# A decoder on one core: rotary turning inside a causal attention, half by half, with the second norm on another engine

### Which function is being tuned?

```python
# x and context are cut to 16 sequences of 64 tokens; x: [1024, 128]
x = _layernorm(x + cross_attention(x, ctx))          # L1_xattn: q from x, k and v from ctx
# L1_ffn, its first part; h goes on to a router and eight experts
def _attention(x, wq, wk, wv, wo):                   # called as h = x + _attention(_rmsnorm(x, g1), ...)
    q, k, v = (heads(x @ w) for w in (wq, wk, wv))
    q = q * cos + _rotate_half(q) * sin
    k = k * cos + _rotate_half(k) * sin
    scores = jnp.einsum('bhqd,bhkd->bhqk', q, k) * scale
    scores = jnp.where(causal, -jnp.inf, scores)
    attn = jax.nn.softmax(scores, axis=-1)
    out = jnp.einsum('bhqk,bhkd->bhqd', attn, v)
    return out.transpose(0, 2, 1, 3).reshape(B, S, EMBED) @ wo
```

### Which lines change?

- `small_qkv(..., rotated=...)` is no longer called. `attend` gets `rotary`: it makes K and Q of half 0, then K and Q of half 1, and turns them itself, with the features of half 1 transposed after the first products. For half 1, VectorE makes the two products with cosine and sine, and GpSimd adds them.
- The queries of half 1 of the cross attention are made inside it (`late`), and the norm before it transposes half 0 alone and has no filler products.
- The norm into `X` goes from VectorE to ScalarE, as `rstd * x + offset` with `offset = -mean * rstd`, and runs inside the next attention.
- Six filler products (`warm`) stand behind the cross attention's last projection.
- In each of the four calls of `attend`, the exponentials of a tile are two instructions of 512 elements a row in place of one of 1,024, and the transposes of a tile wait for their half.

```diff
...
 
 def attend(nc, ch, q_ready, k_ready, v_ready=None, values=None, causal=False, zero_keys=0, v_bias=None, loads=(),
            spread_ready=None, wo=None, total=None, add=None, add_row=None, feat=None, feat_bias=None, feat_product=None,
-           outs=(), featT=None, gain=None, shift=None, eps=1e-5, rms=False, second_eps=None, late=None, spread=None):
+           outs=(), featT=None, gain=None, shift=None, eps=1e-5, rms=False, second_eps=None, late=None, spread=None,
+           rotary=None, leave_half=False, warm=0, add_second=None, add_ready=None):
...
+        (rot_done, rot_read, rot_mixed, rot_added, rot_turned, rot_feat) = stage_semaphores(
+            nc, ch, "rot_done", "rot_read", "rot_mixed", "rot_added", "rot_turned", "rot_feat") if rotary is not None else (None,) * 6
+        second_applied, offset_done = stage_semaphores(nc, ch, "second_applied", "offset_done") if len(outs) > 1 \
+            else (None, None)
+        offset = sb("offset", [NT]) if len(outs) > 1 else None
...
+        ROT = ((1, 0, 2), (0, 0, 4), (1, 1, 2), (0, 1, 4))
+        QK = (QT, KT)
+
...
             half_ready(pool, spread_ready, 1)
+            def add_turned(n):
+                m, half, _bank = ROT[n]
+                pool.wait_ge(rot_read, 2 * n + 2)
+                pool.tensor_tensor(QK[m][:, cols(half)], QK[m][:, cols(half)],
+                                   ch["A"][:, TH * m:TH * (m + 1), :].rearrange("p t d -> p (t d)"), ALU.add).then_inc(rot_added, 1)
+
             for t in range(0 if spread is None else 2, NT):
-                if t % TH == 0:
+                if rotary is not None and t == 0:
+                    pool.wait_ge(rot_mixed, 1)
+                elif rotary is not None and t == TH:
+                    pool.wait_ge(rot_added, 1)
+                elif t % TH == 0:
                     half_ready(pool, k_ready, t // TH)
                 if t >= 2:
                     pool.wait_ge(scores_done, t - 1)
                 spread_keys(pool, ch, t).then_inc(keys_spread, 1)
+                if rotary is not None and t in (1, 2):
+                    add_turned(t + 1)
             if add_row is not None:
                 pool.wait_ge(arrived, 16 * len(loads))
                 for half in range(2):
...
             def exponentials(t):
                 s = t % 2
                 act.wait_ge(centred, t + 1)
-                act.activation(Pr[:, s, :, :], Pr[:, s, :, :], ACT.Exp, scale=-scale if zero_keys else scale)\
-                    .then_inc(exp_done, 1)
+                for m in range(2):
+                    act.activation(Pr[:, s, 8 * m:8 * m + 8, :], Pr[:, s, 8 * m:8 * m + 8, :], ACT.Exp,
+                                   scale=-scale if zero_keys else scale).then_inc(exp_done, 1)
                 if zero_keys:
                     if t >= 2:
                         act.wait_ge(sum_pad, t - 1)
...
                 act.wait_ge(late_done, 1)
                 act.activation(QT[:, cols(1)], psum[:, 5, :], ACT.Copy).then_inc(late_kept, 1)
 
+            if rotary is not None:
+                act.wait_ge(rot_turned, 1)
+                act.activation(rotary[2][:, cols(1)], psum[:, 7, :], ACT.Identity, scale=par[:, rotary[6]:rotary[6] + 1])\
+                    .then_inc(rot_feat, 1)
+            if add_second is not None:
+                add_second(act)
             if late is not None:
                 act.wait_ge(late_turned, 1)
                 act.activation(late[2][:, cols(1)], psum[:, 5, :], ACT.Copy).then_inc(late_feat, 1)
+                if values is None:
+                    keep_late()
             if values is not None:
                 keep_values(0)
             for t in range(NT + 2):
                 if t < NT:
                     exponentials(t)
-                if t == 0 and late is not None:
+                if t == 0 and late is not None and values is not None:
                     keep_late()
                 if t == 0 and values is not None:
                     keep_values(1)
...
                                    bias=par[:, feat_bias:feat_bias + 1]).then_inc(feat_kept, 1)
                 act.wait_ge(feat_kept, 2)
             if featT is not None:
-                for half in range(2):
+                for half in range(1 if leave_half else 2):
                     act.wait_ge(x_turned, half + 1)
                     act.activation(featT[:, cols(half)], psum[:, 4 + half, :], ACT.Identity,
                                    scale=par[:, gain:gain + 1] if gain is not None else 1.0,
                                    bias=par[:, shift:shift + 1] if shift is not None else 0.0).then_inc(x_kept, 1)
-                act.wait_ge(x_kept, 2)
+                act.wait_ge(x_kept, 1 if leave_half else 2)
+
+        def apply_second(act):
+            act.wait_ge(root_done, 2)
+            act.wait_ge(offset_done, 2)
+            for t in range(NT):
+                act.activation(outs[1][:, t, :], total[:, t, :], ACT.Identity, scale=rstd[:, 1, t:t + 1],
+                               bias=offset[:, t:t + 1]).then_inc(second_applied, 1)
 
         @block.vector
         def _(dve):
+            def mix(n):
+                m, half, bank = ROT[n]
+                x = by_place(QK[m][:, cols(half)])
+                r = by_place(psum[:, bank + 1, :] if half == 0 else
+                             ch["A"][:, TH * m:TH * (m + 1), :].rearrange("p t d -> p (t d)"))
+                cos, sin = (ch[w][:, :].unsqueeze(1).to_broadcast([P, NT, S]) for w in ("cos", "sin"))
+                dve.wait_ge(rot_done, 2 * n + 1)
+                dve.tensor_tensor(x, by_place(psum[:, bank, :]), cos, ALU.mult).then_inc(rot_read, 1)
+                dve.wait_ge(rot_done, 2 * n + 2)
+                dve.tensor_tensor(r, by_place(psum[:, bank + 1, :]), sin, ALU.mult).then_inc(rot_read, 1)
+                if half == 0:
+                    dve.wait_ge(rot_read, 2 * n + 2)
+                    dve.tensor_tensor(x, x, r, ALU.add).then_inc(rot_mixed, 1)
+
             def scores_of(s):
                 return psum[:, 2 * s:2 * s + 2, :].rearrange("p a (h k) -> p (a h) k", k=S)
 
...
                 dve.wait_ge(proj_done, g + 1)
                 if add_row is not None:
                     dve.wait_ge(row_added, 1 + tiles[0] // TH)
+                if add_ready is not None:
+                    dve.wait_ge(*add_ready)
                 dve.tensor_tensor(total[:, span, :],
                                   psum[:, g, 0:n * P].rearrange("p (t d) -> p t d", d=D),
                                   (add if add_row is None else total)[:, span, :], ALU.add).then_inc(added, 1)
...
                         dve.tensor_scalar(outs[n][:, t, :], total[:, t, :], mv[:, t, 0:1], rstd[:, n, t:t + 1],
                                           ALU.subtract, ALU.mult).then_inc(done, 1)
 
+            if rotary is not None:
+                for n in range(3):
+                    mix(n)
             centre(0)
+            if rotary is not None:
+                mix(3)
             for t in range(NT + 1):
                 if t + 1 < NT:
                     centre(t + 1)
...
             apply(0, 1, applied)
             if len(outs) > 1:
                 for half in range(2):
-                    apply(1, half, second_applied)
-                dve.wait_ge(second_applied, NT)
+                    tiles = slice(half * TH, (half + 1) * TH)
+                    dve.scalar_tensor_tensor(out=offset[:, tiles], in0=mv[:, tiles, 0], scalar=-1.0, in1=rstd[:, 1, tiles],
+                                             op0=ALU.mult, op1=ALU.mult).then_inc(offset_done, 1)
             dve.wait_ge(applied, NT)
 
         @block.tensor
         def _(pe):
             def scores(t):
                 s = t % 2
-                if t == 0 or late is None:
+                if rotary is not None:
+                    if t == 1:
+                        pe.wait_ge(rot_read, 6)
+                    elif t == TH:
+                        pe.wait_ge(rot_added, 2)
+                elif t == 0 or late is None:
                     half_ready(pe, q_ready, min(t, 1))
                 elif t == TH:
                     pe.wait_ge(late_kept, 1)
-                if t == 1:
+                if t == 1 and rotary is None:
                     half_ready(pe, k_ready, 1)
                 if t >= 2:
                     pe.wait_ge(centred, t - 1)
...
                         pe.matmul(psum[:, 2 * s + r, :], ch["identb"][:, :],
                                   ch["causal"][:, :].unsqueeze(1).to_broadcast([P, 8, S]), start=True, stop=False)
                 pe.wait_ge(keys_spread, t + 1)
+                if rotary is not None and t == 0:
+                    pe.wait_ge(rot_mixed, 2)
                 for r in range(2):
                     for b in range(2):
                         feats, keys = slice(64 * r, 64 * r + 64), slice(64 * b, 64 * b + 64)
...
 
             def turn(t):
                 s = t % 2
-                pe.wait_ge(exp_done, t + 1)
```

(61 more changed lines are left out.)

### What does the profiler show before the change?

How to read it: one execution, slowest core, us unless ns; L and a number is a source line. 1 busy time by engine, 2 the same in 40 slices (tenths; PEclk the granted TensorE clock), 3 DMA queues, 4 the chain that set the end, 5 groups by cost and what they waited for, 6 DMA issues and landing times. The chain is left out here.

```text
span 488.1 us, 10731 instructions
## 1 busy us (share of the span) xinstructions
PE 416.2 (85%) x4186; PEld 287.2 (59%) x4186; DVE 345.9 (71%) x752; ACT 287.9 (59%) x502; POOL 185.6 (38%) x150
## 2 busy tenths in 40 slices
PE   2999789988947677989997879789969999999991
PEld 1466325565634554777776546535648788888880
DVE  3487598667977973557446579798877977777764
ACT  1787586638837654776765468417745566666630
POOL 5652285444313602273411363244312034444411
PEclk9999999999987787999999999999996999999996
DMA  3641000000000001200000000000003222221101
GB/s 110 186 122 25 0 0 3 0 2 1 3 2 0 0 1 31 48 3 19 23 8 3 2 2 1 1 1 1 3 1 99 89 93 91 93 92 43 44 1 43
DMA packets 23372, 15.73 MB, mean 32 GB/s; under 512 B 9541, under 2 KB 22042, under 8 KB 23322
## 3 DMA queue, kind: packets, MB, share of 16 engines
q1 hardware_dynamic: 22488, 14.69, 10.1%
q10 hardware_dynamic: 834, 0.37, 0.3%
HBM read 14.49 MB, written 0.56 MB: 31 GB/s over the span
## 5 line engine op out<-in xcount | busy, mean ns | idle before, releaser
L364 POOL TENSOR_TENSOR Kx<-KT,head_of 128x1024 f32<-128x1024 f32 x32 | 60.8, 1910 | 48.7 <-PE psum L744 32.4
L630 DVE TENSOR_REDUCE mx<-psum 128x16 f32<-128x1024 f32 x32 | 39.1, 1222 | 21.9 <-PE psum L744 21.5
L1971 DVE TENSOR_TENSOR psum<-psum,sg 128x512 f32<-128x512 f32 x48 | 33.4, 700 | 22.2 <-PE psum L1386 14.3
L1931 ACT ACTIVATE sg<-psum 128x512 f32<-128x512 f32 x48 | 28.6, 596 | 23.7 <-PE psum L1386 23.7
L554 ACT ACTIVATE Pr<-Pr 128x1024 f32<-128x1024 f32 x32 | 33.8, 1057 | 9.5 <-DVE Pr L639 7.7
L1384 PE MATMUL psum<-XH,WH 128*128 128x512 f32 x96 | 39.0, 407 | 0.4 <-DVE PL L1975 0.4
L1386 PE MATMUL psum<-XH,WL 128*128 128x512 f32 x96 | 38.6, 402 | 0.0
L1385 PE MATMUL psum<-XL,WH 128*128 128x512 f32 x96 | 38.6, 402 | 0.0
L766 PE MATMUL psum<-identf,Pr 128*128 128x128 f32 x256 | 34.5, 277 | 4.7 <-ACT Pr L554 4.4
L568 ACT ACTIVATE PT<-psum 128x512 f32<-128x512 f32 x64 | 34.7, 594 | 5.3 <-PE psum L766 3.9
L744 PE MATMUL psum<-Kx,QT 64*64 64x512 f32 x256 | 34.4, 613 | 0.7 <-ACT QT L346 0.7
(11 more groups left out here) (325 smaller groups left out, 1057.7 us busy)
## 6 DMA issues: line engine op xcount, KB each, us to landing
weight<-routing_rows SPq DMA_DIRECT2D x8, 512.0 KB, 4.6
We<-in_L_ffn_wg_dram SPq DMA_DIRECT2D x8, 192.0 KB, 2.4
We<-in_L_ffn_wu_dram SPq DMA_DIRECT2D x8, 192.0 KB, 2.5
We<-in_L_ffn_wd_dram SPq DMA_DIRECT2D x8, 192.0 KB, 3.9
QKr<-in_L_attn_w_qkv_dram SPq DMA_DIRECT2D x32, 32.0 KB, 1.8
ffw<-in_L_attn_ff_w_dram SPq DMA_DIRECT2D x2, 256.0 KB, 3.2
C<-in_ctx_dram SPq DMA_DIRECT2D x1, 512.0 KB, 4.5
bw<-in_L_ffn_w_dram SPq DMA_DIRECT2D x2, 256.0 KB, 3.8
```

Source lines behind the costliest of these rows:

```text
L364: return pool.tensor_tensor(ch["Kx"][:, t % 2, :, :], ch["KT"][:, tile_cols(t)].unsqueeze(1).to_broadcast([P, 8, P]), ch["head_of"][:, :]. ...
L630: dve.tensor_reduce(mx[:, s, :], scores_of(s), AX, ALU.max).then_inc(max_done, 1)
L1971: dve.tensor_tensor(psum[:, HC + c, :], psum[:, HC + c, :], sg[:, c, :], ALU.mult).then_inc(prod_done, 1)
```

### How long did it take before?

| what | value |
|---|---|
| median of 3 runs | 491.69 us (490.36 to 493.54) |
| the profiled execution | 489.92 us, its span 488.1 us |
| mean granted TensorE clock | 0.946 |
| PE busy | 416.2 us (85%) |
| DVE busy | 345.9 us (71%) |
| ACT busy | 287.9 us (59%) |
| POOL busy | 185.6 us (38%) |

### Faster or slower?

New time over old: 0.9845, so faster.

| | before | changed |
|---|---|---|
| median | 491.02 us (488.85 to 493.54, 4 runs) | 482.12 us (481.24 to 483.93, 4 runs) |
| ratio, 95% interval | | 0.9845 [0.9806, 0.9885] |
| the profiled execution's span | 488.1 us | 480.6 us |
| mean granted TensorE clock | 0.946 | 0.959 |
| DVE busy | 345.9 us | 340.5 us |

The account below looks back on a forecast made before the run. VectorE's work between the cross attention and the causal loop was taken to set the time there. Terms 5.7 + 0.7 + 0.3 - 0.3, about 6.4 us off 491.7, gave a forecast of 485.5 us, range 482.5 to 489.0.

Parts of the forecast that it names:

- VectorE's list of work: Between cross and causal attention: VectorE sets the time; with the list shortened, the first row maximum comes 5.7 us earlier.
- The lead at the first maximum: Causal attention: Q's late two passes (1.4 us) fall where the wait was as long, so the lead is kept.
- Halved exponentials: Four attentions: no effect inside the causal loop; transposes up to 0.4 us sooner at four ends, together about 0.7 us.
- Late queries and no filler ahead of the cross attention: Ahead of the cross attention: late queries and missing filler give about 0.3 us.
- The last of the query's three passes for half 0: Ahead of the first causal scores: Q's last pass is slowed beside GpSimd, with Q's passes done at 321.9 us.
- GpSimd's two additions: Additions moved from VectorE to GpSimd: they cost about 0.3 us.
- The clock: Strongest contrary case: half clock at both junctions, with ScalarE limiting zero-key attention, eats the gain; about 493 us.

### Why was the prediction right in its direction and main term, and low in its sum?

The forecast was 485.5 us, in a range of 482.5 to 489.0, from a base of 491.69. The median was 482.12, 0.4 us beyond the fast end; over the same runs before took 491.02, and the ratio of 0.9845 makes the gain 7.6 us where 6.2 was forecast (484.1 us from the forecast's base, inside the range).

That the sum came near is in part luck, for two errors of about the same size cancel in it: 1.9 us of the lead were lost where the forecast kept them all, and the halved exponentials brought 1.6 us more than the 0.7 that it gave them. By the traces the code that was changed is worth about 6.65 us: 5.85 in the stretch from the norm ahead of the cross attention to the norm behind the causal one, and 0.8 in the two attentions ahead of it.

- **VectorE's list of work is what bounded the junction of the two attentions, and about 5.7 us come off ahead of the first row maximum: held.** From the start of the cross attention's output `C` to the causal attention's first row maximum it took 15.70 us and takes 9.71, 5.99 less. With the turning alone put back ahead of the attention it took 14.30, at a full TensorE clock; with the second norm alone put back on VectorE it took 10.91. This shortened list is the main cause of the measured gain: in the whole stretch, 89.60 us before and 83.75 changed, putting the turning back costs 2.65 us and the second norm back on VectorE 1.19. Leaving out the six filler products costs 2.45, so the held clock comes close behind, and whole exponentials cost 1.49. They sum to 7.8, more than the 5.85 that all parts together bring, so the parts are not independent. The likely reason, which no run tested, is that the fillers pay only where VectorE waits for TensorE: in the old kernel VectorE was at its second norm until 318.4 us, about when the slow first product came.
- **The lead at the first maximum is kept: wrong.** 1.88 us of it are lost at once. The argument was that the query's late two passes on VectorE stand between the first and second centring (the subtraction of the maximum), where before the wait was as long. That wait is not there: in the kernel before, the second maximum follows the first centring without one, and VectorE waits only ahead of the third:

```profile
330.29 1.23 DVE L639 TENSOR_TENSOR Pr<-psum,mx 128x1024 f32<-128x1024 f32 x1
331.43 1.22 DVE L630 TENSOR_REDUCE mx<-psum 128x16 f32<-128x1024 f32 x1
...
335.27 1.22 DVE L630 TENSOR_REDUCE mx<-psum 128x16 f32<-128x1024 f32 x1 [1.37 <-PE psum L744]
```

  And the argument left out TensorE: the late query's products (2.1 us), both halves of the values (2.3 us) and tile 1's scores now stand on TensorE between the first maximum and tile 0's transposes, without a gap. The transposes follow 5.50 us behind the maximum where it was 3.62. With ScalarE's exponentials started 1.7 us sooner it was still 5.49, which leaves TensorE's queue as the cause; no run changed its order.
- **Halved exponentials, nothing inside a loop and up to 0.4 us at each of four ends, about 0.7 us in all: mis-sized, and the part on the loop failed for the cross attention.** They are worth about 2.3 us: 0.49 in the first attention, 0.31 in the zero-key one, 0.98 in the cross attention and 0.52 in the last. With whole exponentials alone put back the kernel took 485.37 us. In the cross attention of the kernel before TensorE was busy 19.84 of 20 us:

```profile
286.00:306.00 20.00, 19.84 (x321) 13.13 (x321) 18.44 (x26) 17.17 (x33) 7.83 (x5) 1.00 0.01 2
```

  That looks like a full engine (the ends of matmuls are modelled in this profile), but the scores came every 3.01 us there and now come every 2.95 (12.05 and 11.81 us for four tiles). From the second tile's transposes to the last tile's it took 18.09 us and takes 17.66, so 0.43 of the 0.98 us come inside the loop. The causal period did stay, 3.38 us in both.
- **Late queries and no filler ahead of the cross attention, 0.3 us: right.** With whole exponentials in both, the way from the norm ahead of the cross attention to `C` is 40.46 us before and 40.07 changed, 0.39 less.
- **The last of the query's three passes for half 0 is slowed beside GpSimd: wrong.** It took 0.69 us while GpSimd was spreading keys. The passes that add, of the kernel before (first fence) and the changed one (second):

```profile
320.60 0.69 DVE L451 TENSOR_TENSOR KT<-KT,A 128x512 f32<-128x512 f32 x1
...
322.53 1.29 DVE L451 TENSOR_TENSOR QT<-QT,A 128x512 f32<-128x512 f32 x1
...
325.05 1.07 DVE L451 TENSOR_TENSOR KT<-KT,A 128x512 f32<-128x512 f32 x1
...
327.35 1.77 DVE L451 TENSOR_TENSOR QT<-QT,A 128x512 f32<-128x512 f32 x1
```

```profile
315.81 0.69 DVE L675 TENSOR_TENSOR KT<-KT,psum 128x512 f32<-128x512 f32 x1
...
317.96 0.69 DVE L675 TENSOR_TENSOR QT<-QT,psum 128x512 f32<-128x512 f32 x1
```

  Before, both inputs lay in SBUF and three of the four passes ran beside GpSimd's spreading of keys; now one input is in PSUM. The slowed passes took 1.07 to 1.77 us, the others 0.69. The Trainium skill, "SBUF — State Buffer", section "Who interferes with whom", has a VectorE instruction with two SBUF inputs contend with a GpSimd instruction that reads SBUF; these durations agree. No run changed the place of this input alone, so its share of the gain is argued, not shown.
- **GpSimd's two additions cost about 0.3 us: not found.** They take 1.27 us each, and no run isolated them.
- **The clock.** The windows show its two levels, 1.2 and 2.4 GHz, as 0.50 and 1.00. Ahead of the low stretch from 316 us in the kernel before TensorE had been busy 0.48 of 2 us (312 to 314) and 1.23 of 2 (314 to 316); with the fillers, in the changed kernel, it was busy 1.78 of 2 (309 to 311) and 1.10 of 2 (311 to 313) and the clock stayed at 1.00. Fillers alone, in the kernel before, left 0.59 from 318 to 322 us, though TensorE had been busy 1.63 of 2 (313 to 315) and 1.42 of 2 (315 to 317): how busy it was does not tell the two apart, and the reason stays open. The Trainium skill, "TensorE: Matmul & The Clock Gate", Part 1, "The HAM clock gate", warns that the same kernel meets a different number of slow products from run to run. That the clock differs from run to run is seen here: in thirteen executions of the kernel before its mean over the span went from 0.936 to 0.953.

Outside this block the changed profile is another 1.65 us shorter. Halving explains 0.49 of it in the first attention; in the second attention, that with zero keys, the clock stood at 0.79 (104 to 112 us; 1.00 before) and took more than its part back: 34.38 us against 33.34. The rest, 2.20 us net, lies in stages whose code is unchanged and where the clock differed (0.86 against 0.81 from 150 to 200 us, 1.00 against 0.96 from 60 to 104); why it differed was not tried, and it is no gain of the change.

### What carries over to other kernels?

At a junction between stages, list what each engine does ahead of the first instruction of the next loop, and move out whatever its first tile does not read; here that, with the clock held, brought the first tile's maximum 5.99 us nearer. Then make the same list for the engine behind it, since it becomes the limit at once: 1.88 us went back to TensorE's queue. A loop whose engine shows 99% busy can still get shorter when another engine hands over sooner (3.01 to 2.95 us a tile here); compare its period, and the time between its instructions, before calling it full.

### What did the runs show of the hardware that was not expected?

With six filler products of 1.46 us together the clock stayed at 1.00 at the junction in all five traces of the changed kernel and its variants that have them, and without them it was 0.50 from 311 to 316 us; in the kernel before they did not hold it (0.59 from 318 to 322 us, time unchanged at a ratio of 0.9994). Such fillers are to be tried in the kernel that they are for; what decides is open. An exponential of 1,024 elements a row takes 1.06 us and two of 512 take 1.15 us from the start of the first to the end of the second, so halving costs ScalarE only 0.09 us a tile. Eight tiles of the norm take 3.17 us on ScalarE against 2.14 on VectorE, yet moving them off VectorE gained 1.19 us here, where ScalarE was idle.
